# Routed feed-forward: slot numbers for VectorE's one-hots from a PSUM bank, and three tiles' key one-hots on VectorE

## The diff under test

In the routed feed-forward TensorE copies `iota1` into PSUM bank 6, by one matmul with the identity, ahead of the transposes of the slot numbers. VectorE's query comparisons read the 1..128 from there rather than from SBUF. For tiles 4, 9 and 14 (`KEYS_DVE`) VectorE makes the key columns too, with one comparison of 256 elements ahead of that tile's query comparison. GpSimd's subtractions and ScalarE's two steps run over the other 13 tiles, and TensorE's wait for `Sk` counts those alone. In layer one the copy of `iota1` waits for `centred` to reach 3 (bank 6 has been read by then).

```
+KEYS_DVE = (4, 9, 14)
+KEYS_ACT = [t for t in range(NT) if t not in KEYS_DVE]
 SIGNALS: kdiff=NT, kabs=NT, Sk=NT -> kdiff=len(KEYS_ACT), kabs=len(KEYS_ACT), Sk=len(KEYS_ACT)
...
 GpSimd
-                for t in range(NT):
-                    if t >= 8:
-                        pool.wait_ge(*at("Sk", i, t - 7))
+                for n, t in enumerate(KEYS_ACT):
+                    if n >= 8:
+                        pool.wait_ge(*at("Sk", i, n - 7))
                     j, r = spot(t)
-                    nc.gpsimd.tensor_tensor(KD[:, t % 8], iota1[:, 0:NK].unsqueeze(1).broadcast_to([P, G, NK]),
+                    nc.gpsimd.tensor_tensor(KD[:, n % 8], iota1[:, 0:NK].unsqueeze(1).broadcast_to([P, G, NK]),
...
 VectorE
                 for t in range(NT):
                     j, r = spot(t)
+                    if t in KEYS_DVE:
+                        nc.vector.tensor_tensor(
+                            S[:, t // TB, t % TB, G * NQ:].rearrange("p (g s) -> p g s", g=G),
+                            ps[:, 6, 0:NK].unsqueeze(1).broadcast_to([P, G, NK]),
+                            posT[:, j, r + G:r + 2 * G].unsqueeze(2).broadcast_to([P, G, NK]), ALU.is_equal)
                     nc.vector.tensor_tensor(
                         S[:, t // TB, t % TB, 0:G * NQ].rearrange("p (g s) -> p g s", g=G),
-                        iota1.unsqueeze(1).broadcast_to([P, G, NQ]),
+                        ps[:, 6, 0:P].unsqueeze(1).broadcast_to([P, G, NQ]),
                         posT[:, j, r:r + G].unsqueeze(2).broadcast_to([P, G, NQ]), ALU.is_equal
                         ).then_inc(sem("S", i), 1)
...
 ScalarE: abs and relu over n in range(len(KEYS_ACT)), t = KEYS_ACT[n], KD[:, n % 8]
...
 TensorE
+                if i == 0:
+                    pe.wait_ge(sem("centred"), 3)
+                mm(ps[:, 6, 0:P], ident, iota1, start=True, stop=True)
                 pe.wait_ge(*at("pos", i, 2))
...
-                        pe.wait_ge(*at("Sk", i, t + 1))
+                        pe.wait_ge(*at("Sk", i, sum(m <= t for m in KEYS_ACT)))
```

More of the change, by code:

```diff
@@ L121 @@
                 prob=G * B, PTp=G * B, PT=G * B, outp=G * B, O=G * B, scat=NT, shares=1, nulls=2, nullk=B,
-                xn_high=2 * NC, xn_parts=NC, posTs=1, kdiff=NT, kabs=NT, Sk=NT, sig=2),
+                xn_high=2 * NC, xn_parts=NC, posTs=1, kdiff=len(KEYS_ACT), kabs=len(KEYS_ACT), Sk=len(KEYS_ACT), sig=2),
     "moe": dict(gatep=1, pick=2, rank=2, columns=2, distance=len(PICK_ACT), act_rows=len(PICK_ACT), rows=4, index=2, counts=1, passed=7, expgap=2, mix=1, table=1,
@@ L1279, in ffn, with keys_one_hot @@
                 preload(ACT.Exp)
-                def keys_one_hot(t):
-                    act.wait_ge(*at("kabs", i, t + 1))
-                    nc.scalar.activation(S[:, t // TB, t % TB, G * NQ:], KD[:, t % 8].rearrange("p g s -> p (g s)"),
+                def keys_one_hot(n):
+                    t = KEYS_ACT[n]
+                    act.wait_ge(*at("kabs", i, n + 1))
+                    nc.scalar.activation(S[:, t // TB, t % TB, G * NQ:], KD[:, n % 8].rearrange("p g s -> p (g s)"),
                                          ACT.Relu, scale=-1.0, bias=warm[:, 0:1]).then_inc(sem("Sk", i), 1)
[L1287 to L1292, removed]
+                for n in range(len(KEYS_ACT)):
+                    act.wait_ge(*at("kdiff", i, n + 1))
+                    nc.scalar.activation(KD[:, n % 8], KD[:, n % 8], ACT.Abs).then_inc(sem("kabs", i), 1)
+                    if n:
+                        keys_one_hot(n - 1)
+                keys_one_hot(len(KEYS_ACT) - 1)
                 for b in range(B):
```

## What the kernel has to compute

```
q_logits = einsum('bnd,gd->bgn', x, w_qr);   q_top, q_idx = top_k(q_logits, 128)
kv_logits = einsum('bnd,gd->bgn', x, w_kvr); kv_top, kv_idx = top_k(kv_logits, 64)
queries = x[bidx, q_idx];  key_values = x[bidx, kv_idx]        # g = 4 groups, b = 2
q = queries @ w_q;  k, v = split(key_values @ w_kv);  v = v * sigmoid(kv_top)
o = softmax(q k / 8, with one null key) v;  o = (o @ w_out) * sigmoid(q_top)
result = mean of o over the groups that picked a token, null_token where none did
```

## Where the time went without the edit

| | |
|---|---|
| median of three runs | 832.02 us (829.0 to 835.29) |
| the profiled execution's own time | 831.72 us |
| its span, first to last instruction | 830.0 us |
| mean granted TensorE clock, as a share of 2.4 GHz | 0.889 |
| gather stage of layer one | about 43.3 to 62.4 us |
| gather stage of layer three | about 364.0 to 383.1 us |

### Its profile

One profiled execution on the slowest core, in us unless ns is written; L12 is line 12 of the kernel. 1 busy time (PEld: TensorE's weight loads), 2 busy tenths in 40 slices (PEclk: granted clock), 3 DMA queues, 4 the chain that ended last, 5 costly groups with the idle time before them and its releaser, 6 DMA issues.

```text
span 830.0 us, 13258 instructions
## 1 busy us (share of the span) xinstructions
PE 660.6 (80%) x4646; PEld 485.0 (58%) x4646; DVE 466.8 (56%) x1417; ACT 444.5 (54%) x839; POOL 324.2 (39%) x387
## 2 busy tenths in 40 slices
PE   6879788549999998139789579999928856999990
PEld 4657577222222224036579569999826756999990
DVE  7885748951111114886665825555755783555572
ACT  5476332569999996536631634434507264444450
POOL 1183232302233221247130456775532045677553
PEclk9799999759999999559999669999958977999995
DMA  9200000458200000000000276666530027666654
GB/s 332 81 0 1 1 1 2 141 182 290 101 1 2 1 2 1 1 0 1 1 1 7 53 282 203 196 203 199 163 108 0 1 53 253 224 194 209 202 163 159
DMA packets 35541, 83.27 MB, mean 100 GB/s; under 512 B 5008, under 2 KB 19728, under 8 KB 34960
## 3 DMA queue, kind: packets, MB, share of 16 engines
q1 hardware_dynamic: 30352, 71.81, 26.3%
q0 software_dynamic: 5120, 10.58, 4.7%
HBM read 65.56 MB, written 16.81 MB: 99 GB/s over the span
## 4 chain that ended last, share of the span: by engine, by line
PE 56%; DVE 19%; ACT 10%; issue 7%; DMA 4%; POOL 3%; SPq 0%; DVEq 0%; ACTq 0%; POOLq 0%
PE ps L1925 18%; PE ps L1936 8%; PE ps L1837 7%; PE ps L1627 4%; PE ps L1732 4%; ACT arena L1408 3%; PE ps L1820 3%; ACT arena L1317 2%; DVE arena L704 2%; DVE arena L702 2%; PE ps L1691 1%; DVE stats L609 1%; POOL arena L502 1%; DMA arena<-xs,wqk 1%; PE ps L1912 1%
## 5 line engine op out<-in xcount | busy, mean ns | idle before, releaser
L1925 PE MATMUL ps<-arena 128*128 128x256 f32 (+1 forms) x768 | 154.0, 352 | 2.3 <-issue 1.2
L1463 ACT ACTIVATE arena<-ps,arena 128x256 f32<-128x256 f32 (+1 forms) x192 | 84.1, 438 | 126.4 <-issue 76.5
L1925 PEld LDWEIGHTS ps<-arena 128*128 128x128 f32 x768 | 128.4, 195 | 17.8 <-issue 3.5
L1408 ACT ACTIVATE arena<-ps 128x1024 f32<-128x1024 f32 (+2 forms) x160 | 135.8, 957 | 3.8 <-PE ps L1820 2.5
L941 DVE SCALAR_TENSOR_TENSOR arena<-ps,arena 128x256 f32<-128x256 f32 (+1 forms) x192 | 84.4, 440 | 81.2 <-ACT arena L1463 79.2
L582 POOL DMA_INDIRECT yd<-arena,wqk x80 | 78.6, 983 | 67.5 <-DVE arena L963 56.5
L546 POOL DMA_INDIRECT arena<-xs,wqk x80 | 77.6, 970 | 31.4 <-issue 15.2
L1837 PE MATMUL ps<-arena 128*32 128x512 f32 (+3 forms) x768 | 83.2, 505 | 2.7 <-DVE arena L1174 1.6
L534 POOL TENSOR_SCALAR_AFFINE_SELECT arena<-arena 128x512 f32<-128x512 f32 x64 | 40.6, 634 | 111.7 <-ACT arena L1408 111.7
L1936 PE MATMUL ps<-arena 128*128 128x128 f32 x640 | 79.5, 275 | 2.0 <-DVE arena L963 2.0
L1936 PEld LDWEIGHTS ps<-arena 128*128 128x128 f32 x640 | 75.2, 192 | 2.5 <-issue 2.4
(11 more groups left out here) (294 smaller groups left out, 1215.9 us busy)
## 6 DMA issues: line engine op xcount, KB each, us to landing
arena<-in_wall SPq DMA_DIRECT2D x48, 836.0 KB, 4.6
arena<-scr_q SPq DMA_DIRECT2D x8, 512.0 KB, 6.9
arena<-scr_k SPq DMA_DIRECT2D x8, 512.0 KB, 7.8
arena<-yd SPq DMA_DIRECT2D x8, 512.0 KB, 5.5
xs<-Xn SPq DMA_DIRECT2D x8, 260.0 KB, 4.8
scr_q<-arena SPq DMA_DIRECT2D x4, 384.0 KB, 4.6
scr_k<-arena SPq DMA_DIRECT2D x4, 384.0 KB, 4.4
arena<-xs,wqk POOLq DMA_INDIRECT x80, 3.4
```

Of the source, the lines that this page charges most:

```text
L1408: nc.scalar.activation(dst, src, ACT.Exp, scale=AD ** -0.5).then_inc(sem("exp", i), 1)
L1463: nc.scalar.activation(sl[:, k % 3, 0:rows], ps[:, k % 3, 0:rows], ACT.Silu, bias=raw[:, slot, EW_BA + f:EW_BA + f + 1]).then_inc(sem("sil ...
L1925: ins = mm(ps[:, bank, 0:rows], raw[:, slot, w + P * f:w + P * (f + 1)], xTt[:, j % 2, 0:rows], start=True, stop=True)
```

## Expected

GpSimd's 1.03 us a tile was taken to bound the gather at 2.4 GHz, TensorE itself at 1.2 GHz. Savings of 3.8 + 3.1 = 6.9 us gave 825.0 us, with 819.5 to 829.5 holding eight cases in ten.

## Measured

The edit saved 1.0% of the run time.

Twelve runs of each kernel: 831.8 us before (827.99 to 838.04), 825.15 us after (816.02 to 828.46). The ratio is 0.9898, 95% interval 0.9862 to 0.9933; it is taken over the undisturbed runs alone (one of the twelve after was in a slower state), so it is not the quotient of these medians, 0.992. 825.0, a gain of 0.85%, was forecast. The interval holds 0.99 too, so these runs do not decide on which side of the prediction's bound of 1% the change lies. The profiled execution took 822.56 us with a span of 820.8 at a mean granted clock of 0.902 of 2.4 GHz (before: 830.0 and 0.889).

What follows compares the result with a forecast made beforehand.

Steps and rivals of the forecast that it cites:

- bound of 1%: Whole kernel: about 1%, 8.3 us, can be told from no change; faster means under 823.7 us, given 0.35.
- The turns: Gather: VectorE and GpSimd, both reading SBUF, alternate, some 0.53 and 0.49 us each; a PSUM input ends this.
- The rival that the turns remain: Gather: `posT` still in SBUF keeps VectorE and GpSimd alternating; gain 3.4 us, 828.3 us; chance 10%.
- Points 1 to 4: Gather: VectorE's comparisons 0.65 us each, its three key comparisons 1.1 in all, GpSimd's subtractions 0.70 each, ScalarE 0.72 a tile.
- Point 5: Start of the gather's matmuls: 0.53 us earlier in layer one, 0.73 us in layer three.
- Point 6: Matmul copying the numbers: 0.20 us ahead of layer one's transposes (0.12 to 0.35), hidden by ScalarE's table load.
- Point 7: Gather's body: TensorE never waits, 0.69 us a tile at 2.4 GHz; saves 3.8 us in layer one, 3.1 in three.
- the sum said 6.9: Total saving in us: 3.8 in layer one's gather plus 3.1 in layer three's.
- the clock gains too: Gather: less TensorE idle time lets its clock stay up, 1.5 us in layer one, 1 in three; 822 to 823.5; chance 20%.
- the forecast's own case: Whole kernel: 825.0 us with the gathers' low clock stretches staying, 3.3 us in layer one, 4.6 in three; chance 60%.
- Point 8: Behind the gather: GpSimd's stall of VectorE's tiny step shrinks from 1.89 us but gives nothing, TensorE next late within 0.1.

Runs made afterwards that it cites:

- experiment 1: Kernel after, but both comparisons read the numbers from SBUF again, three tiles' keys still on VectorE; 832.02 us against 830.71 before, ratio 1.0014.
- experiment 2: Kernel after with `KEYS_DVE` empty: numbers from PSUM, all 16 tiles' keys left to GpSimd and ScalarE; 823.48 us, ratio 0.9879 to before.
- experiment 8: experiment 1 with VectorE making the keys of tiles 1 to 15, GpSimd and ScalarE only tile 0's; 834.15 us in one run.
- experiment 7: Kernel after without the second part of the gather's matmuls (product with `xn_low` left out); 823.66 us in one run.
- experiment 5: experiment 1 plus twelve filler matmuls ahead of the first transposes of the probabilities; 829.57 us against 833.4 before, ratio 0.997.
- experiment 9: experiment 1 with GpSimd's two long operations waiting for the first sigmoid step; 828.79 us against 832.77 before, ratio 0.9954.
- experiment 3: Kernel after plus unread filler matmuls in the gather: ten ahead of layer three's transposes, nine behind the transposes in both layers; 820.69 us, ratio 0.9863 to before.
- experiment 4: experiment 3 plus twelve filler matmuls ahead of the first transposes of the probabilities; 818.84 us, ratio 0.9857 to before.
- experiment 6: experiment 4 with seven instead of ten fillers ahead of layer three's transposes; 817.87 us against 833.4 before, ratio 0.9833.
- experiment 10: experiment 6 with GpSimd's two long operations waiting for the first sigmoid step; 815.26 us against 832.77 before, ratio 0.9826.

## Review

### Why the prediction was right

- *The turns (its second part).* Shown by experiments 1, 2 and 8: 967 and 1022 ns with both inputs in SBUF beside GpSimd, 681 and 615 with one in PSUM, 0.69 alone. The Trainium skill's rule (page "SBUF — State Buffer", section "Who interferes with whom") holds for the comparisons with these numbers. The section excepts VectorE's two-port modes from the half on instructions with one SBUF input, which the prediction left out; line 782 has one input, and GpSimd held it for up to 3.90 us. Whether it ran in such a mode no run shows. The rival that the turns remain, because `posT` is in SBUF, falls; its sum came out in experiment 1, where they do remain: the last comparison ended 16.16 us after the start (16.1 there), and each gather gained 1.8 us.
- *Points 1 to 4.* VectorE's spacing is 0.61 us (0.65 taken, bounds 0.60 and 0.69) and 0.33 for the keys; it ends 10.65 us after its start, 11.5 forecast, 10.6 the low bound. GpSimd's subtraction is spaced 7.49 / 13 = 0.58 us; 0.70 was too much. The row it came from has no repeated operand, which may be the reason: the one of GpSimd's two long operations with repeated operands takes 3.61 us for 2048 elements, the one without 4.17. The operations differ too, so that is not shown. ScalarE's 0.705 was forecast as 0.72. The split of the keys was costed as harmless, and it is also useless for the time (experiment 2): the three tiles relieve two engines that no longer bound anything.
- *Point 5.* From first comparison to first matmul 2.24 and 2.19 us after, 3.15 in both layers before; 2.4 was forecast.
- *Point 6.* The copy of the numbers puts 0.33 us ahead of the transposes in layer one (43.25 to 43.58), 0.20 taken, 0.35 the bound. The chain of the kernel after runs over ScalarE's table load there, so it costs nothing, as said.
- *Point 7.* TensorE never waits, and experiment 7 shows that it is the bound. Tiles are 0.70 to 0.71 us apart rather than 0.69. The size was too small for another reason: the low stretches. The forecast left layer one its 3.3 us at 1.2 GHz and had 4.6 in layer three; there were none and 3.7. The gathers gave 9.0 us where the sum said 6.9. This is the rival "the clock gains too", at 20%, and not the forecast's own case. The prediction held against it that TensorE's idle gap is still there. The gap had shrunk, from 3.67 to 2.76 us ahead of the first gather matmul of layer one, and in eleven of the twelve traces the fall went with it. The clock fell to 1.2 GHz for some 3.3 us in that gather in the kernel before and in experiments 1, 5 and 9, all with 3.67 us idle; it did not in the kernel after and experiment 2 (2.76), 8 (2.79), 3, 4, 6 and 10 (0.70). In experiment 7, with 2.76 us idle and half of the matmuls, it fell. So the 1.5 us of layer one come with the change and are not scatter; what decides the fall is not shown. Windows of that gather in experiment 1, then in 2:

```profile
53.00:56.00 3.00, 3.00 (x11) 2.50 (x11) 3.00 (x4) 2.59 (x8) 3.00 (x4) 0.52 0.00 0
```
```profile
50.90:62.50 11.60, 11.54 (x64) 9.63 (x64) 8.47 (x20) 10.92 (x32) 9.81 (x14) 1.00 0.00 0
```

- *Point 8.* The stall of the sigmoid step shrank to 1.42 and 0.16 us, and from the gather's copy to the `vproj` that waits for it the time fell from 9.57 to 9.33 us in both: 0.24 each, where 0.1 was said. What I did not see is how near this stall is. Experiments 1 and 9 show that it can take 1.6 of 1.8 us back, and in experiment 7 it took 2.3 of the 2.5 us that layer one's gather had become shorter. The change keeps its gain because VectorE, with the PSUM input, still ends 3.2 and 4.8 us ahead of the gather's copy (3.2 before), not only because TensorE is fed faster.
- *The total.* 825.15 against 825.0 is luck. The means of the twelve runs, 831.9 and 823.8 us, are 8.1 us apart, and in the profile the gathers and point 8 give 9.0 + 0.5 us: the sum of 6.9 was too small, mainly by the low stretches of point 7. In the profiled executions another 3.6 and 1.2 us went in the rest of the two layers, of which 0.24 each are point 8. In the trace of before the clock fell in the softmax, where layer one lost 2.9 us and layer three 1.0 (table under experiment 9); these windows are of before, then of after at the same place of the layer:

```profile
90.00:94.00 4.00, 1.75 (x7) 1.58 (x8) 3.00 (x8) 1.66 (x3) 2.02 (x4) 0.77 0.00 0
94.00:98.00 4.00, 4.00 (x22) 3.28 (x21) 2.48 (x6) 1.48 (x5) 0.63 (x3) 0.80 0.00 0
```
```profile
86.00:90.00 4.00, 2.04 (x13) 1.56 (x14) 3.08 (x8) 1.38 (x3) 2.41 (x4) 1.00 0.00 0
90.00:94.00 4.00, 3.99 (x29) 3.24 (x28) 2.91 (x8) 1.27 (x3) 1.21 (x2) 1.00 0.00 0
```

  That is the clock's scatter and not shown to be the change's doing. That stretch took 23.6 us or more in 7 of the 16 layers without softmax fillers, 4 of 8 with the numbers from SBUF and 3 of 8 with the numbers from PSUM, and 22.6 us in all 8 with those fillers (experiments 4, 5, 6 and 10; one trace of each). A like scatter lies ahead of layer one's gather, where all kernels run the same instructions but for the copy of the numbers: the first comparison came at 42.95 to 48.63 in the twelve traces. TensorE's products with two columns took, in the timelines of the kernel after and of experiment 1:

```profile
32.07 4.37 PE L1604 MATMUL ps<-nullk,arena 128*128 128x2 f32 x32
```
```profile
33.92 6.99 PE L1604 MATMUL ps<-nullk,arena 128*128 128x2 f32 x32
```

  The clock granted in these stretches was 0.83 and 0.50.

  One profile against another can't tell an effect of 3 us here; the gathers' lengths can, and the ratios.

Open: why a tile takes 0.70 us and not 0.69, what makes the clock fall in the softmax in some executions only, and whether the fillers there prevent it: eight layers without a fall speak for it, the times do not show it. More fillers, in the products ahead of layer one's gather, were not tried.

### What to carry to other kernels

Where VectorE and GpSimd run side by side and both show one pace, look at VectorE's inputs: with two in SBUF they take turns, and a copy of the constant one in PSUM by a matmul in TensorE's idle time ends it. (TensorE writes to PSUM only in these traces: its output is `ps` in every group. So the first section's "all of them read and write" SBUF is too wide for TensorE's writes.) Before a stage is made shorter, look at what GpSimd starts at its end, and which small VectorE step lies behind it: a long GpSimd operation can hold that step up to its own end and take most of the gain back (1.6 of 1.8 us in experiment 1). TensorE's idle stretches ahead of a dense stage can be filled with matmuls nobody reads, as many as end before the next needed one at the lower clock's price; in layer three's gather that gave 1.7 us.

### What the runs showed of the hardware that was not expected

- A VectorE operation on four elements, one input, was held for 3.46 and 3.90 us, up to the end of a GpSimd operation of 4.18 us that had started ahead of it; with that operation out of the way it takes 0.16.
- A comparison with one input in PSUM is no slower than with both in SBUF and GpSimd idle: 681 ns on the mean against a median of 680 ns (experiment 8), both spaced 0.61 us.
- A float32 filler of 128 columns costs 0.43 us at 1.2 GHz (ten in 4.3 us).
